# Second token routing moved out of a stage of its own and into the steps of the second attention

**Trace summary.** One profiled execution on the slowest core, in us unless ns is written; L12 is line 12 of the kernel. 1 busy time (PEld: TensorE's weight loads), 2 busy tenths in 40 slices (PEclk: granted clock), 3 DMA queues, 4 the chain that ended last, 5 costly groups with the idle time before them and its releaser, 6 DMA issues. The chain is left out here.

```text
span 2690.1 us, 38378 instructions
## 1 busy us (share of the span) xinstructions
PE 2424.8 (90%) x14156; PEld 1549.4 (58%) x14156; DVE 1440.5 (54%) x3595; ACT 955.4 (36%) x1650; POOL 862.5 (32%) x906
## 2 busy tenths in 40 slices
PE   6999999569999995689999999999987749999998
PEld 3444444436666664356666666666654646666665
DVE  5899999612222224667667777667761542222221
ACT  4666665301011011145455555455443641101100
POOL 2567777711111111223343333342310361111111
PEclk9999999679999997689999999999998559999999
DMA  9001011132232225936756667656630922323221
GB/s 278 17 32 40 32 39 42 46 135 95 100 135 94 100 96 178 147 63 109 121 96 127 110 105 114 117 98 117 108 44 29 354 107 77 109 96 125 97 96 52
DMA packets 224182, 274.23 MB, mean 102 GB/s; under 512 B 20695, under 2 KB 203733, under 8 KB 224034
## 3 DMA queue, kind: packets, MB, share of 16 engines
q1 hardware_dynamic: 206806, 236.21, 36.7%
q0 software_dynamic: 12592, 33.26, 3.4%
q10 hardware_dynamic: 4636, 2.79, 0.4%
HBM read 180.04 MB, written 92.67 MB: 101 GB/s over the span
## 5 line engine op out<-in xcount | busy, mean ns | idle before, releaser
L2042 DVE TENSOR_REDUCE b_mneg<-b_p_s 128x1 f32<-128x512 f32 (+3 forms) x1024 | 418.5, 482 | 52.7 <-PE b_p_s L2259 51.7
L1871 ACT ACTIVATE b_pt<-b_p_t 128x512 f32<-128x512 f32 x448 | 297.4, 703 | 226.2 <-PE b_p_t L2271 226.2
L2258 PE MATMUL b_p_s<-b_ks,b_qs 96*128 96x512 bf16 (+3 forms) x1024 | 240.3, 310 | 13.5 <-issue 12.6
L2270 PE MATMUL b_p_t<-b_qs,b_ks 99*128 99x512 bf16 (+3 forms) x1024 | 234.3, 301 | 8.5 <-ACT b_pt L1871 7.2
L1008 PE MATMUL m_p_h<-m_xeT,m_w 128*128 128x512 f32 x512 | 224.4, 596 | 4.1 <-DMA m_w<-in_L_ffn_w 4.1
L1017 PE MATMUL m_p_y<-m_w,m_hT 128*128 128x256 f32 x1024 | 225.0, 380 | 1.5 <-issue 0.8
L1459 PE MATMUL n_p_y<-n_w,n_hT 128*128 128x256 f32 x1024 | 225.0, 380 | 1.5 <-issue 0.8
L1450 PE MATMUL n_p_h<-n_xeT,n_w 128*128 128x512 f32 x512 | 224.6, 597 | 0.9 <-DVE n_xeT L1344 0.9
L1017 PEld LDWEIGHTS m_p_y<-m_w,m_hT 128*128 128x128 f32 x1024 | 193.2, 190 | 30.9 <-issue 5.3
L1459 PEld LDWEIGHTS n_p_y<-n_w,n_hT 128*128 128x128 f32 x1024 | 193.2, 190 | 30.9 <-issue 5.2
L1169 POOL DMA_INDIRECT out_x<-n_ye,n_dest x64 | 63.0, 985 | 409.8 <-DVE n_ye L1359 403.1
(11 more groups left out here) (414 smaller groups left out, 4380.2 us busy)
## 6 DMA issues: line engine op xcount, KB each, us to landing
m_w<-in_L_ffn_w SPq DMA_DIRECT2D x32, 1024.0 KB, 8.4
n_w<-in_L_ffn_w SPq DMA_DIRECT2D x32, 1024.0 KB, 8.3
parts<-b_qp SPq DMA_DIRECT2D x16, 1536.0 KB, 6.0
b_qs<-parts SPq DMA_DIRECT2D x192, 128.0 KB, 4.7
b_ks<-parts SPq DMA_DIRECT2D x192, 128.0 KB, 7.3
b_xr<-x SPq DMA_DIRECT2D x17, 512.0 KB, 9.0
rows<-a_zero SPq DMA_DIRECT2D x16, 520.0 KB, 11.0
m_xe<-rows SPq DMA_DIRECT2D x16, 520.0 KB, 3.4
```

What stands on the lines that cost most here:

```text
L1871: nc.scalar.activation(pt[:, g, lo:hi], scores, ACT.Exp).then_inc(exp_ev, 1)
L2042: red = lambda i, src: V.tensor_reduce(to(i), src, AX.X, ALU.max, negate=True)
L2258: mm(p_s[:, m, lo:hi], query(i), keys(i), start=True, stop=False, skip_group_check=True)
L2270: mm(p_t[:, bank, lo:lo + SEQ - j * P], key(j), queries(j), start=True, stop=False, skip_group_check=True)
```

**Starting point.**

- time, median of 3: 2693.42 us (2693.41 to 2694.45)
- profiled execution: 2691.83 us, span 2690.1 us
- PE, DVE, ACT, POOL busy over the span: 90%, 54%, 36%, 32%
- stretch 1516 to 1573 us, one step of `b`: busy of PE, DVE, ACT, POOL: 56.24, 39.57, 29.21, 19.48 us; granted clock 1.00
- stretch 2093 to 2216 us, the routing of `n`: busy of PE, DVE, ACT, POOL: 76.13, 67.86, 69.33, 61.66 us; granted clock 0.56
- eight fp32 transposes in `b` (line 2193), by the timeline: 1.04 us
- logits in `n` (line 1400), 24 records in the chain at 2149.92 us: 5.12 us
- table load of ScalarE in `n`: 1283 ns
- DVE's wait ahead of its copy of a group's sums (line 2011), one case: 1.41 us
- the DVE routing operations of stage `a` on 128x64 (lines 573 to 593): 0.17 to 0.22 us each

**Task.**

```python
x = L0_attn_a_x                      # (16, 512, 256) float32
x = x + attn_a(layernorm(x))         # 16 heads of 16, a window of 5 and the first token
x = x + ffn(layernorm(x))
x = x + attn_b(layernorm(x))         # 16 heads of 16, causal, scores times a gate per head
x = x + ffn(layernorm(x))

def ffn(x, Wg, w1, w2):              # x: 8192 tokens of 256; 16 experts of 1024; C = 512
    gate = softmax(x @ Wg, axis=-1)
    idx = argmax(gate, axis=1)
    gates_s = take_along_axis(gate, idx[:, None], axis=1)[:, 0]
    onehot = one_hot(idx, E)
    loc = sum((cumsum(onehot, axis=0) - 1) * onehot, axis=1)   # place in the expert's queue
    valid = loc < C
    dispatched = zeros((E, C + 1, d)).at[idx, minimum(loc, C)].set(x)[:, :C]
    h = relu(einsum('ecm,emf->ecf', dispatched, w1))
    expert_out = einsum('ecf,efm->ecm', h, w2)
    return expert_out[idx, minimum(loc, C - 1)] * (gates_s * valid)[:, None]
```

**Patch.** Stage `n` keeps only its experts (the function that stage `m` already used). Stage `b` gets the routing: batch r is routed in step r+4. DVE takes the statistics while it adds the residual in step r+3; ScalarE takes the root ahead of its part of the split and normalises one tile behind each of heads 0 to 3; TensorE turns the tiles behind heads 4 and 6, makes the logits behind head 8 and the count behind head 13; DVE chooses behind heads 9 to 12 and settles the places behind head 14. GpSimd scatters batch r in step r+5, behind the splits of queries and keys and ahead of the copies for the groups' sums. One more step is added at the end, and the scatter of the last batch stands behind it. The residual rows live in three buffers in turn. The buffer in DRAM between the attention and the second routing, `x3`, is gone: stage `b` writes the output tensor itself.

```diff
...
-def stage_moe(nc, name, x, wg, w1, w2, tok, rows, out, zero_rows, skip):
...
+        residual = lambda b: pay[:, b % PB, :, 0:D]
+        mean2 = lambda b: pay[:, b % PB, :, MEAN]
+        rstd2 = lambda b: pay[:, b % PB, :, RSTD]
+        routing = lambda b: [route[:, b % 2, i, :] for i in range(7)]
+        xs2, x2T = cx, xT
...
+        p_r = p_p[:, 1, 0:BT * EXPERTS]
...
+            step(BATCH + 3, 1, proj=False, s=False, t=False, fin=False)
...
-                    sp.dma_start(xr[:, :, :], x_v[:, bass.ds(BT * (k - 3), BT), :]).then_inc(xr_in, 16)
+                    wait(sp, scattered[(k - 3) % PB], 16 * BT * ((k - 3) // PB))
+                    sp.dma_start(residual(k - 3), x_v[:, bass.ds(BT * (k - 3), BT), :]).then_inc(xr_in, 16)
...
+            def scatter(r):
+
+                best, rden, idx, place, valid, at, miss = routing(r)
+                num = toks[:, BT * r:BT * r + BT]
+                row = pay[:, r % PB, :, :]
+                pool.wait_ge(placed, r + 1)
+                ch.mark(pool.tensor_scalar(valid, place, float(CAP), None, ALU.is_lt))
+                ch.then(pool.tensor_scalar(at, idx, float(CAP), None, ALU.mult))
+                ch.then(pool.tensor_tensor(at, at, place, ALU.add))
+                ch.mark(pool.tensor_tensor(row[:, :, GATE], rden, valid, ALU.mult))
+                ch.mark(pool.tensor_copy(row[:, :, NUM], num))
+                ch.then(pool.tensor_scalar(miss, at, -float(N_TOK), None, ALU.add))
+                ch.then(pool.tensor_tensor(miss, miss, num, ALU.subtract))
+                ch.then(pool.tensor_tensor(at, miss, valid, ALU.mult))
+                ch.then(pool.tensor_scalar(at, at, float(N_TOK), None, ALU.add))
+                ch.then(pool.tensor_tensor(at, at, num, ALU.add))
+                pool.tensor_copy(slot[:, BT * r:BT * r + BT], at).then_inc(routed, 1)
+                pool.wait_ge(routed, r + 1)
+                for i in range(BT):
+                    t = BT * r + i
+                    pool.indirect_dma_start(rows[:, :], bass.IndirectOffsetOnAxis(ap=slot[:, t:t + 1], axis=0), row[:, i, :], None).then_inc(scattered[r % PB], 16)
...
                     pool.tensor_tensor(flat(qp[:, 2, :, :]), flat(qf[:, :, :]), flat(qp[:, 1, :, :]), ALU.subtract).then_inc(q_parts, 1)
+                if live(k - 5):
+                    scatter(k - 5)
                 if t:
                     for j in range(HG):
...
+            scatter(BATCH - 1)
...
+            def deviation2(r):
+                act.wait_ge(var2, r + 1)
+                nc.scalar.activation(rstd2(r), tmp2[:, 0, :], ACT.Sqrt).then_inc(sd2, 1)
+                nc.scalar.activation(warm[:, :], ident[:, 0:1], ACT.Exp)
+
+            def normalise2(r, i):
+                if i == 0:
+                    act.wait_ge(sh2, r + 1)
+                    act.wait_ge(ct_ps, min(r + 2, BATCH))
+                    wait(act, xt2_ps, DC * r)
+                row = pay[:, r % PB, i, :]
+                last = nc.scalar.activation(xs2[:, i, :], row[:, 0:D], ACT.Identity, scale=row[:, RSTD:RSTD + 1], bias=shift2[:, i:i + 1])
+                if i == BT - 1:
+                    last.then_inc(xs2_ok, 1)
+
+            def turned2(r, c):
+                act.wait_ge(xt2_ps, DC * r + c + 1)
+                nc.scalar.copy(x2T[:, c, :], p_p[:, 1, :]).then_inc(xt2_ok, 1)
+
+            def gates(r):
+                act.wait_ge(ex_in, r + 1)
+                nc.scalar.activation(ex[:, :, :], ex[:, :, :], ACT.Exp).then_inc(ex_out, 1)
+
+            def route_after(r, h):
+
+                if h < BT:
+                    normalise2(r, h)
+                if h == 5:
+                    turned2(r, 0)
+                if h == 7:
+                    turned2(r, 1)
+                if h == 11:
+                    gates(r)
...
                         normalise(k + 1)
+                if live(k - 4):
+                    deviation2(k - 4)
+                if proj:
                     highs(k)
...
+                            if live(k - 4):
+                                route_after(k - 4, GH * j + g)
+                elif live(k - 4):
+                    for h in range(HEADS):
+                        route_after(k - 4, h)
...
+            def statistics2(r, i):
+                dve.wait_ge(o_ev, BT * r + i + 1)
+                ch.mark(V.bn_stats(bn2[:, i, :], residual(r)[:, i, :]))
+
+            def variances2(r):
+                ch.settle()
+                ln_stats(nc, ch, bn2, mean2(r), tmp2, var2)
+
+            def scales2(r):
+                dve.wait_ge(sd2, r + 1)
+                wait(dve, xs2_ok, r)
+                ch.then(V.reciprocal(rstd2(r), rstd2(r)))
+                V.scalar_tensor_tensor(shift2[:, :], mean2(r), -1.0, rstd2(r), ALU.mult, ALU.mult).then_inc(sh2, 1)
+
+            def choose_top(r):
+                best, rden, idx, place, valid, at, miss = routing(r)
+                dve.wait_ge(lg_ps, r + 1)
+                wait(dve, routed, r - 1)
+                ch.then(V.tensor_reduce(one(best), tiles_of(p_r), AX.X, ALU.max))
+                V.tensor_tensor(ex[:, :, :], tiles_of(p_r), by_tok(best), ALU.subtract).then_inc(ex_in, 1)
+                ch.mark(V.tensor_tensor(pick[:, :, :], tiles_of(p_r), by_tok(best), ALU.is_ge))
+
+            def choose_first(r):
+                best, rden, idx, place, valid, at, miss = routing(r)
+                ch.settle()
+                ch.then(V.scalar_tensor_tensor(pick[:, :, :], pick[:, :, :], -float(EXPERTS), by_exp, ALU.mult, ALU.add))
+                ch.mark(V.tensor_reduce(one(idx), pick[:, :, :], AX.X, ALU.min))
+
+            def choose_hot(r):
+                best, rden, idx, place, valid, at, miss = routing(r)
+                ch.settle()
+                ch.then(V.tensor_scalar(idx, idx, float(EXPERTS), None, ALU.add))
+                ch.then(V.tensor_tensor(hot[:, :, :], by_exp, by_tok(idx), ALU.is_equal))
+                V.tensor_copy(hot_b[:, :, :], hot[:, :, :]).then_inc(hot_ok, 1)
+
+            def settle_gate(r):
+                best, rden, idx, place, valid, at, miss = routing(r)
+                dve.wait_ge(ex_out, r + 1)
+                ch.mark(V.tensor_reduce(one(rden), ex[:, :, :], AX.X, ALU.add))
+                ch.then(V.tensor_reduce(one(seen[:, 1, :]), hot[:, :, :].rearrange("p t e -> p e t"), AX.X, ALU.add))
+                ch.mark(V.reciprocal(rden, rden))
+                ch.mark(V.tensor_tensor(seen[:, 0, :], seen[:, 0, :], seen[:, 1, :], ALU.add))
+
+            def settle_places(r):
+                best, rden, idx, place, valid, at, miss = routing(r)
+                ch.settle()
+                dve.wait_ge(cum_ps, r + 1)
+                ch.mark(V.tensor_tensor(loc[:, :, :], tiles_of(p_r), hot[:, :, :], ALU.mult))
+                V.tensor_copy(seen_b[:, :], seen[:, 0, :]).then_inc(seen_ok, 1)
+                ch.settle()
+                V.tensor_reduce(one(place), loc[:, :, :], AX.X, ALU.add).then_inc(placed, 1)
+
+            def route_after(r, h):
+
+                if h == 9:
+                    choose_top(r)
+                if h == 10:
+                    choose_first(r)
+                if h == 11:
+                    choose_hot(r)
+                if h == 12:
+                    settle_gate(r)
+                if h == 14:
+                    settle_places(r)
...
+                if live(k - 4):
+                    variances2(k - 4)
...
+                    wait(dve, xt2_ps, DC * (k - 4))
...
+                if live(k - 4):
+                    scales2(k - 4)
...
-                        x_t = xr[:, i, :]
+                        x_t = residual(k - 3)[:, i, :]
                         V.tensor_tensor(x_t, p_p[:, i % 2, 0:D], x_t, ALU.add).then_inc(o_ev, 1)
+                        if i:
+                            statistics2(k - 3, i - 1)
+                    statistics2(k - 3, BT - 1)
                 def sums_out(j):
                     dve.wait_ge(pv_ps, HG * (k - 2) + j + 2)
                     V.tensor_copy(flat(oT[:, bass.ds(j, 1), :]), p_p[:, 0, :]).then_inc(ot_ok, 1)
 
-                if s or t:
-                    for j in range(HG - 1):
+                for j in range(HG):
+                    for h in range(GH * j, GH * j + GH):
                         if s:
-                            for g in range(GH):
-                                maxima(k, par, GH * j + g)
-                                if k == 1 and GH * j + g in policy:
-                                    policy[GH * j + g]()
-                        if t:
-                            sums_out(j)
-                if s:
-                    for g in range(GH):
-                        maxima(k, par, GH * (HG - 1) + g)
-                        if k == 1 and GH * (HG - 1) + g in policy:
-                            policy[GH * (HG - 1) + g]()
+                            maxima(k, par, h)
+                        if k == 1 and h in policy:
+                            policy[h]()
```

(133 more changed lines are left out.)

374 lines of the change are left out of this document (removed).

**Predicted.** The prediction took PE, busy 99% in the attention, to hide nothing added to it. From 2693.4 us it took 81 for the end and added 90 for routing and 66 for scatter stalls: 2768, called 2769 us, range 2700 to 2820.

**Outcome.** The kernel now needs 1.8% more time.

The kernel after takes 2740.49 us (median of 4 runs, 2739.35 to 2742.62), the one before 2693.41 (4 runs). The ratio is 1.018, 95% interval 1.0162 to 1.0198: slower by 1.8%, 47 us. The prediction had 2769 with a range of 2700 to 2820. The profiled execution took 2742.62 us, its span is 2740.8 (before 2690.1, so 50.7 more).

The account below looks back on a forecast made before the run.

Parts of the forecast that it names:

- The gain at the end: Between the attention's last residual add and the first expert matmul: the gap shrinks from 137.5 to about 56 us, gaining 81.
- The scatter: On GpSimd ahead of the copy for a group's sums: 8.0 us of scatter, a 5.5 us stall in twelve steps, 66 us.
- The count of steps: In the attention: the scatter stalls the twelve steps 5 to 16.
- The routing's work in the steps: In thirteen attention steps (4 to 16): 4.9 us of TensorE and 2.0 net of DVE each, 90 us.
- The logits: On TensorE in the attention's steps: sixteen passes at 0.213 us, 3.4 us a batch.
- DVE's small operations: Between heads in the attention: roughly 3.4 us mostly exposed, one lot hidden in 1.4 us of idle time, 2.0 us net.
- The way to the other side: In the attention: only PE's 4.9 us count and the scatter stalls nothing, 2676 us; chance of faster 0.16.

**Why the prediction was right, and which terms were mis-sized.**

The prediction said slower, by 2.8%; it was 1.8%. A loss under 2% counts as "same" here, which had a chance of only 0.04, but the loss is clear of the noise (1.6 to 2.0%). The picture was right: a fixed gain at the end, against costs in every step of an attention in which TensorE has no slack. All three terms were off in size, the gain a little, the other two more and in opposite directions.

**The main cause.** Without the separate routing stage 86.9 us go, but the attention takes 135.1 us longer: 80 of them for the scatter and 55 for the rest of the routing. The scatter's part is what makes the change a loss. GpSimd scatters a batch ahead of the copy that TensorE needs for the sums of its first four heads. Scatter and copy stand in one program order, so the copy starts 7.9 us late and TensorE waits 5.74 us in each of eleven steps (63.1 us in all by the profile of the kernel after). With the scatter put behind that copy and nothing else changed, the kernel took 2662.2 us instead of 2740.5, 1.1% less than the kernel before (2694.9 us in the runs beside it). So this order alone decides between a loss of 47 us and a gain of some 31.

**The gain at the end** (predicted: the 137.5 us between the last residual add of the attention and the first expert matmul shrink to 56, a gain of 81). Nearly right: they shrink to 50.6, a gain of 86.9. The arithmetic of the last scatter starts 23.2 us after the last residual add, where 28 were estimated, and 27.4 us pass from there to the first expert matmul, where the first stage's rows gave 27.2. The last 9.8 of these 27.4 us are the load of the experts' weights, which is issued only at 2260.0 us, 9.1 us after the last indirect DMA's instruction ends.

```profile
2236.34 3.59 PE L1913 MATMUL b_p_p<-b_wg,b_xT 128*128 128x16 f32 x16 [0.67 <-ACT b_xT L1476]
...
2242.96 0.23 POOL L1331 TENSOR_SCALAR b_route<-b_route 128x4 f32<-128x4 f32 x1 [6.74 <-DVE b_route L1700]
```

**The scatter** (predicted: 8.0 us of it ahead of the copy, a stall of 5.5 us in twelve steps, 66 us). The mechanism was right and the size was low: it costs 6.9 us in a full step, 68.3 us against 61.4, and 80 us over the attention, which lasts 984.3 us with the scatter ahead of the copy and 904.3 with it behind. The wait itself was sized nearly right, 63.1 us measured. What the step of the sum left out is TensorE's clock. While TensorE waits, the granted clock falls from 1.00 (2.4 GHz) towards the half (1.2 GHz), and the sums behind the wait take 3.79 us instead of 2.36. With 22 matmuls on constants put into the wait the clock stayed at 1.00, the sums took 2.36 us, and a step got 1.76 us shorter; the kernel with more work in it took 2723.3 us, 17 less (14.5 of them in the attention). The Trainium skill says in "TensorE: Matmul & The Clock Gate", section "Part 1: The HAM clock gate", that the array's default is the halved clock and that activity releases it; the trace agrees, 0.61 in the sums behind the wait and 1.00 where the wait was filled. The count of steps was high by one: step 16 has no splits, so GpSimd gets to its copy early, and only eleven steps stall in full. At 6.9 us each they make 76 of the 80 us; the other 4 lie in the last steps of the attention, and no run takes them apart.

**The routing's work in the steps** (predicted: 4.9 us of TensorE and 2.0 net of DVE in thirteen steps, 90 us). This term was mis-sized: it is 4.15 us a step, and 55 us in all (904.3 us of attention with the scatter out of the way, against 849.2). Two things were wrong in it. The logits were priced at 0.213 us a record, 3.4 us a batch, from the separate routing stage, whose granted clock is 0.56; in the attention it is 1.00, and sixteen records took 1.91 us. Made twice over, a batch's logits took 3.70 us and lengthened a step by 1.8 us where the clock stayed at 1.00, so a set costs 1.8 (in most steps the clock then fell, and the step grew by 3.1). The last batch's logits, made at the end behind idle time, took 3.59 us: there the old price holds.

And DVE's small operations were counted as exposed in all lots but one. The traces read otherwise, though no run takes DVE's part away by itself. DVE copies each group's sums out, and its idle time ahead of that copy (in brackets) is 1.41 us before the change. These are the four copies of a step, before and after:

```profile
1533.37 0.69 DVE L2011 COPY b_oT<-b_p_p 128x512 f32<-128x512 f32 x1 [1.41 <-PE b_p_p L2286]
1542.42 0.69 DVE L2011 COPY b_oT<-b_p_p 128x512 f32<-128x512 f32 x1 [1.41 <-PE b_p_p L2286]
1551.48 0.69 DVE L2011 COPY b_oT<-b_p_p 128x512 f32<-128x512 f32 x1 [1.41 <-PE b_p_p L2286]
1560.54 0.69 DVE L2011 COPY b_oT<-b_p_p 128x512 f32<-128x512 f32 x1 [0.21 <-PE b_p_p L2286]
```

```profile
1580.22 0.69 DVE L1752 COPY b_oT<-b_p_p 128x512 f32<-128x512 f32 x1 [8.39 <-PE b_p_p L2075]
1590.11 0.69 DVE L1752 COPY b_oT<-b_p_p 128x512 f32<-128x512 f32 x1 [1.41 <-PE b_p_p L2075]
1601.14 0.69 DVE L1752 COPY b_oT<-b_p_p 128x512 f32<-128x512 f32 x1 [0.22 <-PE b_p_p L2075]
1610.81 0.68 DVE L1752 COPY b_oT<-b_p_p 128x512 f32<-128x512 f32 x1
```

The group with the logits and three lots of DVE's choosing lies between the second and the third copy. It takes 11.03 us against 9.06: it grows by 1.97 us, hardly more than the logits, while DVE's idle time goes down from 1.41 to 0.22 us. So what DVE fell behind was mostly taken out of that idle time. The group before it, with the transposes, grows by 0.8, the one behind it, with the count and the placing, by 0.6, and the rest of the step by 0.7.

**The way to the other side** (given as 2676 us: only TensorE's work counts and the scatter stalls nothing) needed the scatter out of the copy's way. The change doesn't put it there; where a run did, the time was 2662.2 us. That is under 2676 because the routing cost 55 us in the attention instead of the 64 in that sum, and because the end gained 87 instead of 81.

The errors partly cancel: against the measured terms the sum had 35 us too much for the routing and 6 too little for the gain, which make it too long, and 14 too little for the scatter. That leaves the forecast 27 us too long.

**What to carry to other kernels.**

When work goes onto an engine that "has room", what counts is what stands behind it in that engine's own order: GpSimd was idle for more than half of a step and still held up TensorE by 5.7 us, while the same 8 us of scatter placed one instruction later cost nothing in a full step. Price a matmul from a stretch at the clock that it will run at; the same logits took 3.59 us or 1.91. And a wait on a saturated TensorE is to be priced with the slower matmuls behind it: here 5.7 us of waiting brought 1.4 us more in the sums.

**What the hardware showed beyond that.**

- With the scatter's arithmetic moved ahead of the splits, a wait of 2.9 us was enough for the clock to fall: the granted clock was 0.92 in the wait and 0.62 in the sums behind it, which took 3.82 us and in another step 4.50, against 2.36 without a wait. Halving the wait took 30.8 us of waiting away and made the kernel only 27 us faster (2713.5 us): of the clock's cost nothing came back.
- The clock fell without any wait of TensorE. Behind 3.70 us of matmuls with 16 moving columns each, in the run with the logits made twice, it was 0.50 for two microseconds, though TensorE was busy in all of that window. Three of eleven full steps kept 1.00 all the same. Behind 1.91 us of the same matmuls it stayed at 1.00. Which property of these matmuls matters wasn't tried.
- The scatter's DMAs cost the other engines nothing that can be seen: with the whole scatter behind the copy a step took 61.4 us, as long as one without a scatter. Their issue costs GpSimd. Each of the four indirect DMAs kept it for 0.96 to 1.08 us, 1.27 us from one to the next. The Trainium skill has in "DMA: Bandwidth & Descriptors", section "SWDGE vs HWDGE vs iDMA", that GpSimd's cores compute the descriptors of its DMAs in software; the trace agrees in so far as the copy behind the fourth one starts when that one's 0.96 us end.
- Eleven GpSimd operations on 128x4 elements, 0.19 to 0.23 us each, took 3.0 us up to the first DMA because most of them wait for the one before. They were more than a third of the scatter.
